# Attention scores formed a second time with keys on partitions, instead of transposed probabilities

**Profiler page.** The page is one execution under the profiler, slowest core; times in us unless marked ns, Lnnn a source line. Parts: engine busy times, 40 slices in busy tenths (PEclk is TensorE's granted clock), DMA queues, the critical chain, the costliest instruction groups (busy, mean ns, idle before and its releaser), DMA issues. The chain is left out here.

```text
span 2272.9 us, 40834 instructions
## 1 busy us (share of the span) xinstructions
PE 1916.3 (84%) x10708; PEld 1588.8 (70%) x10709; DVE 1464.4 (64%) x3489; ACT 1291.9 (57%) x2927; POOL 746.4 (33%) x900
## 2 busy tenths in 40 slices
PE   7999746899989888989889988998999852999991
PEld 5677535777778777777777777777777622888881
DVE  5899834677788767778777778777877661222222
ACT  5877514667767657667666666666766520333330
POOL 1677722333332323333323333333233124000005
PEclk9999869899999999999999999999999975999996
DMA  8300004223322422233223322332242005332225
GB/s 187 101 1 1 1 20 94 64 66 76 79 70 49 102 62 63 65 79 75 71 49 89 84 51 66 70 84 71 49 102 54 1 15 190 123 127 88 86 88 157
DMA packets 87745, 168.82 MB, mean 74 GB/s; under 512 B 18903, under 2 KB 62712, under 8 KB 86264
## 3 DMA queue, kind: packets, MB, share of 16 engines
q1 hardware_dynamic: 73096, 152.83, 27.0%
q0 software_dynamic: 3072, 8.39, 1.1%
q10 hardware_dynamic: 11376, 5.41, 0.9%
HBM read 134.21 MB, written 21.89 MB: 69 GB/s over the span
## 5 line engine op out<-in xcount | busy, mean ns | idle before, releaser
L1199 POOL TENSOR_SCALAR probs<-probs,recip 128x128 f32<-128x128 f32 (+7 forms) x512 | 383.4, 751 | 942.4 <-DVE recip L1429 941.6
L1337 ACT ACTIVATE probs<-scores,low 128x128 f32<-128x128 f32 (+7 forms) x512 | 381.7, 746 | 137.8 <-DVE low L1424 73.3
L1345 ACT CAST pt_hi<-turned 128x512 fp32r<-128x512 f32 (+2 forms) x640 | 333.4, 521 | 134.2 <-PE turned L1262 122.3
L1424 DVE CUSTOM_DVE_ANT_0 scores<-scores,near 128x128 f32<-128x128 f32 (+7 forms) x512 | 390.3, 762 | 21.2 <-PE scores L1252 10.8
L1434 DVE TENSOR_TENSOR pt_lo<-turned,pt_hi 128x512 fp32r<-128x512 f32 (+2 forms) x640 | 384.5, 607 | 19.5 <-ACT pt_hi L1345 16.8
L1262 PE MATMUL turned<-ident,probs 128*128 128x128 f32 x2304 | 387.2, 277 | 5.9 <-DVE pt_lo L1434 5.6
L1281 PE MATMUL outs<-pt_hi,v 128*128 128x512 f32 (+2 forms) x640 | 287.3, 449 | 87.5 <-DVE o_t L1440 59.9
L1262 PEld LDWEIGHTS turned<-ident,probs 128*128 128x128 f32 x2304 | 287.8, 143 | 59.3 <-DVE pt_lo L1434 17.4
L1251 PE MATMUL scores<-k_hi,q 128*128 128x512 f32 (+2 forms) x768 | 286.3, 373 | 26.8 <-issue 17.6
L1252 PE MATMUL scores<-k_lo,q 128*128 128x512 f32 (+2 forms) x768 | 265.8, 354 | 0.0
L1282 PE MATMUL outs<-pt_lo,v 128*128 128x512 f32 (+2 forms) x640 | 237.9, 372 | 0.0
(11 more groups left out here) (253 smaller groups left out, 3708.9 us busy)
## 6 DMA issues: line engine op xcount, KB each, us to landing
weights<-in_w_moe SPq DMA_DIRECT2D x41, 2048.0 KB
k_hi<-k_hi SPq DMA_DIRECT2D x96, 256.0 KB, 2.9
k_lo<-k_lo SPq DMA_DIRECT2D x96, 256.0 KB, 4.3
w_raw<-in_w_qkv SPq DMA_DIRECT2D x16, 768.0 KB, 4.3
near<-bias_rows SPq DMA_DIRECT2D x64, 128.0 KB, 2.1
q_swap<-q SPq DMA_DIRECT2D x32, 256.0 KB, 5.0
q<-q SPq DMA_DIRECT2D x32, 256.0 KB, 4.2
q<-q_swap SPq DMA_DIRECT2D x32, 256.0 KB, 2.9
```

What stands on the lines that cost most here:

```text
L1199: nc.gpsimd.tensor_scalar(rows[:], rows[:], recip[:, n:n + 1], 1.0, ALU.mult, ALU.mult).then_inc(s_nm, 1)
L1337: nc.scalar.activation(probs[g][r][:], scores[n % 2][:, 0:width], ACT.Exp, bias=low[:, n:n + 1], scale=-1.0, accum_out=total[:, n:n + 1]). ...
L1345: nc.scalar.copy(hi[:, cols], turned[m % 2][:, out]).then_inc(s_th, 1)
L1424: nc.vector.tensor_tensor_reduce(cols, cols, near[n // NB][:, SEQ - width:], 1.0, 3.0e38, ALU.add, ALU.min, low[:, n:n + 1]).then_inc(s_lo ...
```

**Old kernel.**

| | before |
|---|---|
| time, median of 2 runs (range) | 2273.87 us (2271.71 to 2276.03) |
| profiled execution, its own time | 2274.72 us |
| its span | 2272.9 us |
| TensorE matmul (PE) busy | 1916.3 us (84%) |
| weight load (PEld) busy | 1588.8 us (70%) |
| VectorE (DVE) busy | 1464.4 us (64%) |
| ScalarE (ACT) busy | 1291.9 us (57%) |
| GpSimd (POOL) busy | 746.4 us (33%) |
| mean busy share of the 16 DMA engines, from 500 to 700 us | 0.31 |
| a 128 KB load of near bias from DRAM, issue to landing | 2.1 us |
| a 256 KB copy of a k_hi half, issue to landing | 2.9 us |

**Reference program.**

```python
b, t, _ = x.shape                     # 4, 1024, 256;  H = 16 heads, D = 64
q = jnp.einsum('bte,fe->btf', x, Wq).reshape(b, t, H, D).transpose(0, 2, 1, 3)
...
attn = jnp.einsum('bhtd,bhsd->bhts', q, k) * scale
rel = pos[:, None] - pos[None, :]
bias = rel_emb[_relative_position_bucket(rel)]
attn = attn + bias.transpose(2, 0, 1)[None]
attn = jnp.where(causal[None, None], -jnp.inf, attn)
attn = jax.nn.softmax(attn, axis=-1)
out = jnp.einsum('bhts,bhsd->bhtd', attn, v).transpose(0, 2, 1, 3).reshape(b, t, H * D)
return jnp.einsum('btf,ef->bte', out, Wo)
```

**Change tried.** The scores with queries on partitions are now formed with one product (the high and low parts stacked along the contraction) and serve only for the row minimum; a unit wider than 512 keys is taken in two pieces. The minimum of a group is stored to DRAM as 512 single floats and loaded back as one row of 512 queries, which becomes row 64 of an operand (`QB`) against a row of -1 in `KB`. TensorE then forms the scores again, 128 keys on partitions and up to 512 queries along the free axis, with the minimum subtracted in the product. VectorE adds a transposed near bias to the 36 of 48 chunks of a turn that are near the diagonal. ScalarE takes the exponential twice, once in f32 and once in the rounded type. GpSimd adds the f32 chunks of a group to one tile, TensorE sums that tile over the partitions with a column of ones, and the reciprocal goes through DRAM to 64 partitions, where GpSimd scales the output of the group. The transposes, the scaling of the probabilities, and the row sums of ScalarE are gone. The near bias is kept in both directions. The static list of times becomes a table of places (`ORDER`); its lists for the other engines are left out here.

```diff
-        hot = sb("hot", [33, BIAS_W])
-        row_of_head = sb("row_of_head", [NH, BIAS_W])
+        hot = sb("hot", [33, 2 * BIAS_W])
+        row_of_head = sb("row_of_head", [NH, 2 * BIAS_W])
+            for way in range(2):
+                sp.dma_start(bias_rows[way * NH * P * BIAS_W:(way + 1) * NH * P * BIAS_W].rearrange(
+                    "(h p m) -> h p m", h=NH, p=P),
+                             row_of_head[:, way * BIAS_W:(way + 1) * BIAS_W].unsqueeze(1).broadcast_to(
+                                 [NH, P, BIAS_W])).then_inc(s_bs, 16)
+PBUFS = 4
+BANKS = 3
+ORDER = {
+    "pe": {
+        "by_key": [31, 34, 45, 48, 51, 52, 54, 58, 60, 62, 75, 76, 79, 86, 87, 88, 96, 98, 101, 103, 108, 109, 112,
+            117, 120, 126, 130, 134, 139, 143, 144, 145, 148, 155, 158, 160, 165, 171, 174, 176, 181, 187, 188, 192,
+            193, 197, 200, 203],
...
+        "scores": [-1, 2, 6, 9, 11, 16, 17, 22, 25, 28, 33, 35, 39, 41, 43, 53, 59, 63, 64, 65, 70, 72, 73, 80, 82,
+            85, 91, 99, 102, 105, 106, 110, 113, 114, 118, 121, 125, 131, 132, 140, 142, 147, 152, 157, 159, 161,
+            164, 166],
+        "sum": [57, 90, 100, 135, 150, 178, 186, 210],
...
+    "sp": {
+        "row": [5, 9, 16, 22, 27, 33, 39, 46],
+        "put_recip": [11, 25, 30, 34, 38, 47, 50, 54],
+        "put": [2, 7, 13, 19, 26, 32, 36, 44],
+        "spread": [15, 29, 31, 37, 41, 49, 52, 56],
+        "move": [-11, -6, -4, 12, 14, 17],
...
-        SPAN = UNITS
-        timed = []
-        for n in range(UNITS):
-            timed += [(n, "scores", n), (n + 0.9, "exp", n), (n + 1.05, "scale", n)]
...
+                moves = [[(ka0[A], kb0[A]), (kb1[A], kb0[B]), (ka0[B], ka1[A]),
+                          (qa1[A], qa0[B]), (qa1[B], qa0[B]), (qb1[A], qb0[B])],
+                         [(ka1[A], kb0[B]), (qa0[B], qa0[A])],
+                         [(kb0[S], kb1[S])]]
...
+            def put_low(it, G, b, turn):
+                wait_apart(sp, s_pass, s_low, at_low(it, "lowest", G) if G % 2 else at_low(it, "scores", pieces.index((4 * G + 3, False))))
+                wait_apart(sp, s_pass, s_put, at_dma(it, G) - 16)
+                sp.dma_start(low_rows[4 * G * P:4 * (G + 1) * P].rearrange("(r p) -> p r", p=P),
+                             low[:, 4 * G:4 * G + 4], allow_slow_non_contiguous=True).then_inc(s_put, 16)
+            def put_recip(it, G, b, turn):
+                wait_apart(sp, s_pass, s_rc, at_rc(it, G))
+                wait_apart(sp, s_pass, s_rp, at_dma(it, G) - 16)
+                sp.dma_start(recip_rows[4 * G * P:4 * (G + 1) * P].rearrange("(r p) -> p r", p=P),
+                             recip[:, 4 * G:4 * G + 4], allow_slow_non_contiguous=True).then_inc(s_rp, 16)
...
+                sp.dma_start(rsum[G % 2][:], recip_rows[4 * G * P:4 * (G + 1) * P].rearrange(
+                    "(o n) -> o n", o=1).broadcast_to([DH, CH])).then_inc(s_rb, 16)
...
+            def row(it, G, b, turn):
+                wait_apart(sp, s_pass, s_put, at_dma(it, G))
+                wait_apart(sp, s_pass, s_row, at_dma(it, G) - 16)
+                sp.dma_start(QB[G // 4][(G // 2) % 2][SHIFT:SHIFT + 1, G % 2 * CH:(G % 2 + 1) * CH].bitcast(F32),
+                             low_rows[4 * G * P:4 * (G + 1) * P].rearrange("(o n) -> o n", o=1)).then_inc(s_row, 16)
...
-            def scale(it, n, b, k):
-                wait_apart(pool, s_pass, s_rc, it * UNITS + n + 1)
-                rows = probs[(n // 4) % 2][n % 4]
-                nc.gpsimd.tensor_scalar(rows[:], rows[:], recip[:, n:n + 1], 1.0, ALU.mult,
-                                        ALU.mult).then_inc(s_nm, 1)
...
+            def add(it, m, b, k):
+                alone(it, "add", m)
+                G, j = chunks[m]
+                if j == 1:
+                    wait_apart(pool, s_pass, s_tl, at_tl(it, first_of[G]))
+                wait_apart(pool, s_pass, s_acc, at_acc(it, m) - 1)
+                wait_apart(pool, s_pass, s_exp, at_exp(it, m))
+                cols = cols_of(m)
+                nc.gpsimd.tensor_tensor(acc[G % 2][:, cols], acc[G % 2][:, cols], probs_of(m)[:, cols],
+                                        ALU.add).then_inc(s_acc, 1)
+            def scale(it, G, b, k):
+                j, h, g = G // 4, (G // 2) % 2, G % 2
+                alone(it, "scale", G)
+                if G < 2:
+                    wait_apart(pool, s_pass, s_mr, pair1_index(b, k, 5 + 2 * G) + 1)
+                wait_apart(pool, s_pass, s_oa, at_oa(it, G))
+                wait_apart(pool, s_pass, s_rb, at_dma(it, G))
+                nc.gpsimd.tensor_tensor(o_t[j][h * DH:(h + 1) * DH, g * CH:(g + 1) * CH], o_lo[g][:], rsum[g][:],
+                                        ALU.mult).then_inc(s_os, 1)
...
-                q = Q[j][h][:, i * P:(i + 1) * P]
-                width = (i + 1) * P
-                for c in range(0, width, CH):
-                    cols = slice(c, c + max(2 * P, min(CH, width - c)))
-                    pe.matmul(scores[n % 2][:, cols], q, K_hi[j][h][:, cols], start=True, stop=False)
-                    last = pe.matmul(scores[n % 2][:, cols], q, K_lo[j][h][:, cols], start=False, stop=True)
-                last.then_inc(s_sr, 1)
-            def turn_probs(it, m, b, k):
...
+                pe.matmul(scores[p % BANKS][:, 0:keys.stop - keys.start], QA[j][h][:, i * P:(i + 1) * P],
+                          KA[j][h][:, keys], start=True, stop=True).then_inc(s_sr, 1)
...
-                for r in range(max(0, j - 4 * (G % 2)), 4):
-                    last = pe.transpose(turned[m % 2][:, r * P:(r + 1) * P],
-                                        probs[G % 2][r][:, j * P:(j + 1) * P], ident[:])
-                last.then_inc(s_tr, 1)
+            def by_key(it, m, b, k):
                 G, j = chunks[m]
+                pair, h, g = G // 4, (G // 2) % 2, G % 2
                 if j == 0:
+                    pe.wait_ge(s_row, at_dma(it, G))
+                bank_free(it, "by_key", m)
+                cols = cols_of(m)
+                q = slice(g * CH + cols.start, (g + 1) * CH)
+                keys = slice(j * P, (j + 1) * P)
+                pe.matmul(bank_of("by_key", m)[:, cols], KA[pair][h][:, keys], QA[pair][h][:, q], start=True, stop=False)
+                pe.matmul(bank_of("by_key", m)[:, cols], KB[pair][h][0:SHIFT + 1, keys], QB[pair][h][0:SHIFT + 1, q],
+                          start=False, stop=True).then_inc(s_st, 1)
+            def sum_of(it, G, b, k):
+                pe.wait_ge(s_acc, at_acc(it, last_of[G]))
+                bank_free(it, "sum", G)
+                for r in range(4):
+                    last = pe.matmul(bank_of("sum", G)[:, r:r + 1], acc[G % 2][:, r * P:(r + 1) * P], ones[:],
+                                     start=True, stop=True)
+                last.then_inc(s_sm, 1)
...
-                nc.scalar.activation(probs[g][r][:], scores[n % 2][:, 0:width], ACT.Exp, bias=low[:, n:n + 1],
-                                     scale=-1.0, accum_out=total[:, n:n + 1]).then_inc(s_exp, 1)
...
+                nc.scalar.activation(probs_of(m)[:, cols], bank_of("by_key", m)[:, cols], ACT.Exp,
+                                     scale=-1.0).then_inc(s_exp, 1)
+                act.wait_ge(s_pv, at_pv(it, m) - PTS)
+                nc.scalar.activation(pt_hi[m % PTS][:, cols], bank_of("by_key", m)[:, cols], ACT.Exp,
+                                     scale=-1.0).then_inc(s_th, 1)
...
+                if far:
+                    nc.vector.tensor_reduce(low_far[:, n:n + 1], cols, AX.X, ALU.min).then_inc(s_low, 1)
+                else:
+                    nc.vector.tensor_tensor_reduce(cols, cols, near[n // NB][:, CH - width:], 1.0, 3.0e38, ALU.add,
+                                                   ALU.min, low[:, n:n + 1]).then_inc(s_low, 1)
+            def lowest_of_all(it, G, b, k):
+                dve.wait_ge(s_low, at_low(it, "lowest", G) - 1)
+                four = slice(4 * G, 4 * G + 4)
+                nc.vector.tensor_tensor(low[:, four], low[:, four], low_far[:, four], ALU.min).then_inc(s_low, 1)
+            def add_near(it, m, b, k):
+                G, j = chunks[m]
+                if G % (GROUPS // BODY) == 0 and j == 0:
+                    dve.wait_ge(s_nl[G // (GROUPS // BODY)], it * 64 + 64)
+                dve.wait_ge(s_st, at_st(it, m))
+                at, part = near_cols(m)
+                cols = bank_of("by_key", m)[:, at]
+                nc.vector.tensor_tensor(cols, cols, near_t[G // 2][:, part], ALU.add).then_inc(s_nb, 1)
+            def lo(it, m, b, k):
+                dve.wait_ge(s_th, at_th(it, m))
+                cols = cols_of(m)
+                nc.vector.tensor_tensor(pt_lo[m % PTS][:, cols], probs_of(m)[:, cols], pt_hi[m % PTS][:, cols].bitcast(F32),
                                         ALU.subtract).then_inc(s_tl, 1)
...
+            def recip_of(it, G, b, k):
+                wait_apart(dve, s_pass, s_sm, at_sm(it, G))
```

(203 more changed lines are left out.)

253 lines of the change are left out of this document (152 added, 101 removed).

**After the run.** The edit cost 55.0% of the run time.

The changed kernel takes 3524.68 us (median of 2 runs, 3519.99 to 3529.36), against 2273.87 us before: 1.550 times as long, with a 95% interval of 1.539 to 1.561.

A forecast was written before the change was run, and what follows sets the result against it. VectorE was to become the fullest engine in place of TensorE; 16 turns, each 2 to 6 us shorter, save 32 to 96 us, a longer fill and drain gives back some 10: about 2220 us, range 2125 to 2345 us.

The forecast's parts named there:

- the price of a hop: Store and load through DRAM in the attention: no term in the main sum; 1.3 us for each of 128 groups as a risk.
- strongest way to the other side: Slow hops make TensorE wait at each first chunk by key: 166 us more, about 2385 us; slower by over 2% had chance 0.27.
- Waiting copies: On the hops' queue: a store may wait behind the 256 KB copies, one of two ways given for the slower side.
- TensorE at 70 to 76 us a turn: Attention turn: TensorE's work falls from 82 us to 70 to 76 us as transposes go and scores by key and sums come.
- the 24 us that the transposes were to give back: TensorE in the attention: dropping 144 transposes a turn frees 24 us a turn.
- The sums: TensorE's sums over partitions in the attention: claimed to add some 5 us a turn.
- The count of columns: TensorE, a turn: about 17,400 of some 131,000 streamed columns go, and scores by key add about 39,000 to 43,000.
- VectorE at about 80 us a turn: Attention turn: from 68 us, bias additions add 13.5 us and 16 pieces about 2.5; 32 reciprocals at 5.1 us become eight.
- GpSimd had room for the additions: GpSimd in the attention: it gains work but has room; no size given.
- A turn at 84 to 88 us: Attention turn with VectorE 91 to 95% busy: 2 to 6 us less than before, saving 32 to 96 us over 16 turns.

**Why the prediction was wrong.**

**The main cause.** The changed kernel lost 1251 us because each group of queries goes through DRAM twice, once with its row minima and once with its reciprocals, and the stores that begin these hops write 512 single floats. From the store to the load that waits for it a median of 10.8 us passed for the row minima and 10.5 us for the reciprocals. With the same bytes written as 128 runs of 16 B the median was 2.8 us for the minima, and the kernel took 2662.2 us in place of 3524.7; with the hops left out it took 2515.2 us. So 1009 of the 1251 us are the hops, and 862 of them come from the shape of the stores alone. Of the rest, some 240 us, 62 came back when GpSimd's additions, which slow VectorE's subtraction, were cut to 8 columns with the hops out; what is left is argued below from TensorE's rows.

**The step that failed first: the price of a hop.** The prediction's sum held no term for the hops at all. It named them as its strongest way to the other side, a store of 512 single floats that takes well over three us, and gave them 1.3 us a group and 2385 us, a price for which the kernel before had no row; the runs show 7.9 us a group (1009 us over 128 groups). The mechanism was the right one, the size six times too small. The hop could have been bounded only by a store of many tiny runs, and the profile of before had none: the 128 KB load that landed in 2.1 us moves 128 runs of 1 KB. Where a new path has no row, a range that ended at 2345 us, below the prediction's own price for the hops, was too sure of it. The Trainium skill, DMA: Bandwidth & Descriptors, under Specifications, gives 512 B as the least transfer for full rate and says that smaller ones are read, modified and written. Both stores here lie below that bound: the trace agrees for runs of 4 B, at 10.8 us, and shows 2.8 us for runs of 16 B.

**Waiting copies: not it.** The prediction also feared that the stores would wait behind the 256 KB copies of the same queue. This is not borne out: stores of minima with no other copy or load issued near them took a median of 10.3 us too, and as 128 runs, on the same queue with the same copies, 2.8. What a store did wait behind is another store of single floats. With the minima alone stored as 128 runs (3109.2 us), a median of 8.5 us passed from their store to the load where a store of 512 single reciprocals had been issued in the 8 us before, and 3.2 us elsewhere.

**TensorE at 70 to 76 us a turn: wrong.** The prediction let TensorE's work fall by 6 to 12 us a turn, from 82. Without the hops, and with GpSimd's additions cut to 8 columns, the turn still took 100.5 us, 10 us more than before, and TensorE was busy 89.4 us of it. The step that failed is above all the 24 us that the transposes were to give back. These come from the busy time of their group of rows, and TensorE begins the next product before the last has drained: from 500 to 1700 us before the change its groups add up to 1860 us against a busy time of 1090, so for TensorE the overlap is not small. What a product takes from the others is the time from its start to the next start. The timeline shows it (start, length), first before the change and then in the run without hops and with small additions:

```profile
700.59 0.60 PE L1262 MATMUL turned<-ident,probs 128*128 128x128 f32 x4
700.94 0.36 PE L1281 MATMUL outs<-last_hi,v 128*128 128x256 f32 x1
```

```profile
715.63 1.08 PE L1533 MATMUL by_key<-ones,acc 128*128 128x1 f32 x8 [1.64 <-ACT pt_hi L1619]
716.57 0.67 PE L1499 MATMUL scores<-k_a,q_a 128*128 128x384 f32 x1
```

Four transposes hold TensorE for 0.35 us, 88 ns each, where their row has a mean of 277 ns; eight sums of one column hold it for 0.94 us, 118 ns each. Added up in this way over 1200 us of either trace, each product up to the next start or its own end, the parts make up TensorE's busy time:

| TensorE, us a turn | before | hops out, additions cut |
|---|---|---|
| transposes | 14.2 | |
| scores with queries on partitions | 19.3 | 11.4 |
| scores by key | | 21.8 |
| sums over partitions | | 8.7 |
| all other products | 48.6 | 47.5 |
| busy in all | 82.1 | 89.4 |

So 22.1 us went out, 14.2 of them the transposes, and 30.5 us came in. The sums took 8.7 us where some 5 were forecast. The count of columns was less far off: by the counts and shapes of the rows some 20,400 of 124,000 columns went and 36,800 came, where the prediction had 17,400 of 131,000 and 39,000 to 43,000. The second column was also run at a lower clock; scaled to the clock of before (0.88 to 0.96) its work would be 82 us, an estimate from these two rows, and as much as before the change.

**VectorE at about 80 us a turn: right, if alone.** The prediction added VectorE's work up to about 80 us. With GpSimd's additions cut to 8 columns and the hops out it was 79.1 us. With the additions in full it was 89.0 us, because the subtraction of two SBUF tiles took 1109 ns in place of 708 at 512 columns. That GpSimd had room for the additions was true of GpSimd's own time and missed this. The Trainium skill, SBUF — State Buffer, section SBUF: two separate sides, says that a VectorE operation with two SBUF inputs and a GpSimd operation that reads SBUF lock one another out: whichever starts first holds the shared ports for its whole instruction. The trace agrees, with 1109 against 708 ns. Cutting the additions was worth 62 us of the time once the hops were out.

**A turn at 84 to 88 us: wrong with the hops and without.** The prediction had VectorE fill 91 to 95% of the turn. The turn took 168.4 us, 104.9 without the hops, and 100.5 with the additions cut as well. With everything that these runs could take away the kernel stood at 2453.0 us, some 180 us above the kernel before. Of the 10.1 us that a turn is still longer, TensorE is busy for 7.3 and idle for 2.8. That this last part is TensorE's own work, as much as before at a lower clock, is argued from these rows and not shown by a run; why the clock stays lower is open, and how much a better order of work would give back was not tried.

**The clock followed the waits.** In the changed kernel TensorE had a granted clock of 0.72 in the attention; with both stores as 128 runs it was 0.84, without hops 0.88, before 0.95 to 0.97. It rises as the waits go, and the products shorten with it: the first product by key of 512 columns went from a mean of 661 ns to 477 with the hops out and the additions cut. So part of the 1009 us of the hops is a TensorE at a lower clock, which these runs don't price apart.

**What to carry to other kernels.**

Price a store by the number and length of its contiguous runs, not by its bytes: 2 KB took 10.8 us as 512 single floats and 2.8 us as 128 runs of 16 B. Where the consumer can read another order (here the softmax cancels a permuted shift, and GpSimd reads the spread in any order), the contiguous side belongs to the store. A hop on the path of an in-order schedule is paid once for each group, here 7.9 us times 128, so measure the new hop by itself before an order of work is built on its price, and look at what else is stored through the same queue. Count what a group of products takes from TensorE by the time from start to start, and not by the group's busy time, which counts overlap as well: the transposes were 24 us a turn by their row and 14.2 by their starts. And look at which SBUF operands VectorE and GpSimd read at the same moment before work is handed to an engine with room.

**What the runs showed of the hardware that was not expected.**

- The store's time is not a straight line in its runs: from store to dependent load 2.8, 4.6 and 10.8 us (least 1.6, 3.0, 8.0) for 128 runs of 16 B, 256 of 8 B and 512 of 4 B.
- A store of 128 runs of 16 B took a median of 8.5 us to its dependent load where a store of 512 single floats was issued on the same queue in the 8 us before, and 3.2 us elsewhere.
- A VectorE subtraction of 512 columns with both operands in SBUF took 708 ns beside tiny GpSimd additions and 1109 ns beside additions of full chunks.
- One-column f32 products, each against a tile that has to be loaded, began a median of 112 ns apart, nearly as far apart as products of 256 columns in the same run (117 and 123 ns for the two products by key).
